# Phi's loads and phi's steps moved behind the first half of the second image tile

## The diff under test

The loads of phi, and all loads queued behind them, are sent when the rows of image tile 1 have been gathered, not those of image tile 0. Phi's steps are moved to later places in the list: `phi_squares` to `phi_norm` from behind the projections of groups 1 and 2 to behind the turn of group 3, the others further on. In the new order `phi_factor` stands ahead of `phi_root`; the two are on different engines, and the factor still waits for the root. All other steps keep their order. The load of `bf` gets a semaphore of its own, for which only `bias_out` waits.

```diff
@@ steps()
-        ("v", 1), ("turn0_h", 2), ("phi_squares",), ("qkv", 1, 2), ("turn0_l", 2), ("qkv", 1, 1), ("phi_sums",),
-        ("keys_out", 1), ("qkv", 2, 1), ("qkv_out", 1, 1), ("qkv", 1, 0), ("v_out", 1), ("phi_root",), ("qkv", 2, 2),
-        ("phi_factor",), ("regroup", 1, 0), ("v", 2), ("keys_out", 2), ("qkv_out", 2, 1), ("phi_spread",),
-        ("v_out", 2), ("qkv_out", 1, 0), ("phi_norm",), ("pair", 1, 0, 0), ("regroup", 1, 1), ("fine", 1),
-        ("mask", 1, 0, 0), ("qkv", 2, 0), ("phi_scale",), ("fine_out", 1), ("qkv_out", 2, 0), ("fuse", 0, 1),
-        ("pair", 0, 0, 2), ("fuse_out", 0, 1), ("stats0", 3), ("pair", 2, 0, 0), ("relu", 0, 0, 2), ("mix", 1, 0, 0),
-        ("mask", 2, 0, 0), ("rstd0", 3), ("pair", 3, 0, 0), ("mix_out", 1, 0, 0), ("phi_high",), ("join", 1, 0, 0),
-        ("norm0", 3), ("mix", 2, 0, 0), ("join_out", 1, 0, 0), ("mask", 3, 0, 0), ("turn0", 3), ("mix_out", 2, 0, 0),
-        ("phi_low",), ("fuse", 1, 1), ("turn0_h", 3), ("join", 2, 0, 0), ("turn0_l", 3), ("pair", 0, 0, 0),
...
+        ("v", 1), ("turn0_h", 2), ("qkv", 1, 2), ("turn0_l", 2), ("qkv", 1, 1), ("keys_out", 1), ("qkv", 2, 1),
+        ("qkv_out", 1, 1), ("qkv", 1, 0), ("v_out", 1), ("qkv", 2, 2), ("regroup", 1, 0), ("v", 2), ("keys_out", 2),
+        ("qkv_out", 2, 1), ("v_out", 2), ("qkv_out", 1, 0), ("pair", 1, 0, 0), ("regroup", 1, 1), ("fine", 1),
+        ("mask", 1, 0, 0), ("qkv", 2, 0), ("fine_out", 1), ("qkv_out", 2, 0), ("fuse", 0, 1), ("pair", 0, 0, 2),
+        ("fuse_out", 0, 1), ("stats0", 3), ("pair", 2, 0, 0), ("relu", 0, 0, 2), ("mix", 1, 0, 0), ("mask", 2, 0, 0),
+        ("rstd0", 3), ("pair", 3, 0, 0), ("mix_out", 1, 0, 0), ("join", 1, 0, 0), ("norm0", 3), ("mix", 2, 0, 0),
+        ("join_out", 1, 0, 0), ("mask", 3, 0, 0), ("turn0", 3), ("mix_out", 2, 0, 0), ("fuse", 1, 1), ("turn0_h", 3),
+        ("phi_squares",), ("join", 2, 0, 0), ("turn0_l", 3), ("phi_sums",), ("pair", 0, 0, 0), ("join_out", 2, 0, 0),
+        ("qkv", 3, 1), ("fuse_out", 1, 1), ("qkv", 3, 2), ("mask", 0, 0, 0), ("phi_factor",), ("qkv_out", 3, 1),
+        ("phi_root",), ("qkv", 3, 0), ("mix", 3, 0, 0), ("keys_out", 3), ("v", 3), ("phi_spread",), ("qkv_out", 3, 0),
+        ("phi_norm",), ("stats0", 4), ("mix_out", 3, 0, 0), ("pair", 0, 1, 2), ("join", 3, 0, 0), ("v_out", 3),
+        ("relu", 0, 1, 2), ("rstd0", 4), ("phi_scale",), ("mix", 0, 0, 0), ("join_out", 3, 0, 0), ("pair", 0, 0, 1),
+        ("norm0", 4), ("mix_out", 0, 0, 0), ("turn0", 4), ("floor", 0, 0, 1), ("join", 0, 0, 0), ("turn0_h", 4),
+        ("phi_high",), ("mix", 0, 2, 1), ("turn0_l", 4), ("pair", 1, 1, 2), ("mix_out", 0, 2, 1),
+        ("join_out", 0, 0, 0), ("v", 4), ("relu", 1, 1, 2), ("join", 0, 2, 1), ("v_out", 4), ("pair", 0, 1, 1),
+        ("join_out", 0, 2, 1), ("pair", 1, 0, 2), ("mask", 0, 1, 1), ("qkv", 4, 1), ("qkv", 4, 0), ("qkv_out", 4, 1),
+        ("qkv", 4, 2), ("floor", 1, 0, 2), ("mix", 0, 1, 0), ("qkv_out", 4, 0), ("keys_out", 4), ("pair", 1, 1, 1),
+        ("mix_out", 0, 1, 0), ("pair", 1, 0, 1), ("mask", 1, 1, 1), ("join", 0, 1, 0), ("relu", 1, 0, 1),
+        ("mix", 1, 2, 1), ("join_out", 0, 1, 0), ("phi_low",), ("stats", 1, 0), ("pair", 2, 0, 1),
...
@@ -438,6 +438,7 @@
 
         bank_full = [sem(f"bank_full{k}") for k in range(8)]
         bank_drained = [sem(f"bank_drained{k}") for k in range(8)]
+        bf_in = sem("bf_in")
         idx_in, tok_in, txt_in, square_in, phi_in_s, tern_in, attn_in, mask_in, layer1_in = (
             sem(n) for n in ("idx_in", "tok_in", "txt_in", "square_in", "phi_in", "tern_in", "attn_in", "mask_in",
                              "layer1_in"))
@@ -555,12 +556,12 @@
             sp.dma_start(w1_s, chunked(w1t, FC)).then_inc(tok_in, 16)
             sp.dma_start(w0_s, w0).then_inc(tok_in, 16)
             sp.dma_start(i_s, interp).then_inc(tok_in, 16)
-            sp.dma_start(bias_row[:, 1, :], bf.partition_broadcast(P)).then_inc(tok_in, 16)
+            sp.dma_start(bias_row[:, 1, :], bf.partition_broadcast(P)).then_inc(bf_in, 16)
 
             sp.dma_start(causal[:, :, :], causal_in).then_inc(mask_in, 16)
 
             for k, n in enumerate((EARLY, GP - EARLY)):
-                sp.wait_ge(gathered[0][0][k], 16 * n)
+                sp.wait_ge(gathered[0][1][k], 16 * n)
             sp.dma_start(phi_t, phi_turned).then_inc(phi_t_in, 16)
             sp.dma_start(scale_c[:, :], scale_in.partition_broadcast(P)).then_inc(phi_t_in, 16)
             sp.dma_start(phi_s, chunked(phi_in)).then_inc(phi_in_s, 16)
@@ -741,7 +742,7 @@
                 drained(act.copy(to, p[0:FC, :]), ("f", n))
 
             def do_level_out(n):
-                act.wait_ge(tok_in, 16 * 7)
+                act.wait_ge(tok_in, 16 * 6)
                 to, cols = (o2, 16 * NB) if n == 2 else (o1, 64 * NB)
                 p = await_fill(act, ("o", n))
                 drained(act.activation(to, p[0:64, 0:cols].rearrange("e (b n) -> e b n", b=NB), ACT.Identity,
@@ -1014,6 +1015,7 @@
 
             def do_bias_out():
                 p = await_fill(dve, ("w0f", 1))
+                dve.wait_ge(bf_in, 16)
                 drained(dve.tensor_tensor(bias_row[:, 1, :], p[:, 0:D], bias_row[:, 1, :], ALU.add), ("w0f", 1))
 
             def do_blend_out(k, v):
@@ -1380,7 +1382,7 @@
                 filled(mm, ("f", n))
 
             def do_level(n):
-                pe.wait_ge(tok_in, 16 * 7)
+                pe.wait_ge(tok_in, 16 * 6)
                 await_drain(pe, ("f", n))
                 f, w, count, cols = (f2, w2_s, 8, 16 * NB) if n == 2 else (f1, w1_s, 2, 64 * NB)
                 p = refill(pe, ("o", n))
```

## What the kernel has to compute

```python
h = tok(x, ...)                                   # gathers by idx0, idx1, idx2
h = concatenate([h, txt], axis=1)                 # 4 x 384 x 192
h = h + attn0(layernorm(h), W_attn, b_attn)       # 12 heads, causal, relu(scores)
h = h + soft_moe(layernorm(h), phi, scale, ...)   # below
h = h + attn1(layernorm(h), ...)                  # decay mask
h = h + ffn(layernorm(h), ...)                    # ternary weights

def soft_moe(x, phi, scale, w1, b1, w2, b2):      # 32 experts, 32 slots
    xn = l2norm(x, axis=2)
    phin = scale * l2norm(phi, axis=0)            # phi is 192 x (32*32)
    logits = einsum('bld,des->bles', xn, phin)
    d_w, c_w = softmax(logits, over slots), softmax(logits, over experts and slots)
    slots = einsum('bld,bles->besd', xn, d_w)
    eo = gelu(slots @ w1 + b1) @ w2 + b2
    return einsum('bkd,blk->bld', eo, c_w)
```

## Baseline

| what | value |
|---|---|
| time, median of 3 runs | 441.55 us (440.39 to 441.56) |
| the profiled execution's own time | 441.93 us |
| its span | 439.8 us |
| PE busy | 412.8 us, 94% |
| DVE busy | 269.4 us, 61% |
| ACT busy | 206.7 us, 47% |
| POOL busy | 159.8 us, 36% |

### Profiler output for the unedited kernel

How to read it: one execution, slowest core, us unless ns; L and a number is a source line. 1 busy time by engine, 2 the same in 40 slices (tenths; PEclk the granted TensorE clock), 3 DMA queues, 4 the chain that set the end, 5 groups by cost and what they waited for, 6 DMA issues and landing times.

```text
span 439.8 us, 9820 instructions
## 1 busy us (share of the span) xinstructions
PE 412.8 (94%) x3683; PEld 349.7 (80%) x3683; DVE 269.4 (61%) x677; ACT 206.7 (47%) x479; POOL 159.8 (36%) x167
## 2 busy tenths in 40 slices
PE   1898979999998999999999999999999999999997
PEld 1676847888663655658999999999999999999996
DVE  4374769688858888773443326232344167799994
ACT  2431556466525353745535444445351014748681
POOL 6777765000447576760000000000000012368883
PEclk9999989999999999999999999999999999999999
DMA  7103812300000000073788787777750000000011
GB/s 195 20 7 78 255 21 67 154 4 3 1 1 1 1 1 0 5 284 121 280 307 297 247 294 245 293 251 297 245 195 0 1 0 1 1 1 1 1 56 54
DMA packets 13705, 47.15 MB, mean 107 GB/s; under 512 B 3984, under 2 KB 8256, under 8 KB 9568
## 3 DMA queue, kind: packets, MB, share of 16 engines
q1 hardware_dynamic: 12288, 45.97, 30.1%
q0 software_dynamic: 1376, 0.59, 1.0%
HBM read 45.38 MB, written 1.18 MB: 106 GB/s over the span
## 4 chain that ended last, share of the span: by engine, by line
PE 66%; DVE 13%; POOL 10%; issue 5%; ACT 3%; DMA 1%; POOLq 0%; DVEq 0%; ACTq 0%
PE ps L1622 16%; PE ps L1341 14%; PE ps L1606 10%; PE ps L1640 7%; PE ps L1612 6%; POOL g L629 6%; PE ps L1516 3%; PE ps L1535 3%; PE ps L1572 2%; DVE sm L1211 2%; ACT ex L838 1%; DVE xn L1104 1%; POOL dw L666 1%; DVE ex L1190 1%; PE ps L1460 1%
## 5 line engine op out<-in xcount | busy, mean ns | idle before, releaser
L1241 DVE TENSOR_TENSOR eok<-ps,eb_s 32x192 f32<-32x192 f32 (+1 forms) x128 | 45.2, 353 | 84.2 <-PE ps L1622 82.7
L868 ACT ACTIVATE hT<-ps,eb_s 128x128 f32<-128x128 f32 x192 | 53.0, 377 | 53.7 <-PE ps L1612 53.6
L1622 PE MATMUL ps<-ew,hT 128*128 128x192 f32 x384 | 70.7, 334 | 0.7 <-ACT hT L868 0.7
L1622 PEld LDWEIGHTS ps<-ew,hT 128*128 128x128 f32 x384 | 61.5, 190 | 4.6 <-ACT hT L868 0.9
L698 POOL MEMSET q_l<- 64x768 f32 x1 | 0.7, 733 | 143.7 <-DVE eok L1241 143.7
L1606 PE MATMUL ps<-slotsT,ew 128*128 128x128 f32 x384 | 48.4, 276 | 0.2 <-issue 0.2
L1606 PEld LDWEIGHTS ps<-slotsT,ew 128*128 128x128 f32 x384 | 46.8, 192 | 0.6 <-issue 0.4
L629 POOL DMA_INDIRECT g<-in_x,idx_s x42 | 41.5, 989 | 14.0 <-issue 12.1
L666 POOL TENSOR_TENSOR dw<-ex,sm 128x512 f32<-128x512 f32 x24 | 24.7, 1050 | 33.5 <-DVE sm L1213 33.5
L1640 PE MATMUL ps<-eok,cwT 128*128 128x192 f32 x192 | 31.9, 326 | 0.0
L1640 PEld LDWEIGHTS ps<-eok,cwT 128*128 128x128 f32 x192 | 31.2, 190 | 0.0
(11 more groups left out here) (223 smaller groups left out, 919.2 us busy)
## 6 DMA issues: line engine op xcount, KB each, us to landing
ew<-in_ew SPq DMA_DIRECT2D x32, 1152.0 KB, 5.1
phi_s<-in_phi SPq DMA_DIRECT2D x1, 1024.0 KB, 9.7
out_tokens<-y_out SPq DMA_DIRECT2D x3, 288.0 KB, 2.2
phi_work<-in_phi_turned SPq DMA_DIRECT2D x1, 768.0 KB, 4.3
eb_s<-in_eb SPq DMA_DIRECT2D x4, 192.0 KB
fw_s<-in_fw SPq DMA_DIRECT2D x1, 768.0 KB, 8.9
g<-in_x,idx_s POOLq DMA_INDIRECT x42, 2.4
wa_s<-in_wa SPq DMA_DIRECT2D x1, 576.0 KB, 5.3
```

The lines of the kernel that those rows point to most:

```text
L868: inst = act.activation(hT[:, j % 2, P * m:P * m + P], ps[2 * (j % 2) + m // 3][:, P * (m % 3):P * (m % 3) + P], ACT.Gelu, bias=eb1_s[:, b ...
L1241: inst = dve.tensor_tensor(eok[NS * j:NS * j + NS, bass.ds(it, 1), b, :].rearrange("p k d -> p (k d)"), ps[4 + j % 2][NS * b:NS * b + NS, ...
L1622: mm = pe.matmul(ps[4 + e % 2][:, 0:D], hT[:, e % 2, P * m:P * m + P], ew2_s[e % RING][:, m, :], start=(m == 0), stop=(m == NC - 1))
```

## Timing with the edit

Slower: a run takes 2.4% more time than it did.

The changed kernel takes 452.37 us (median of 4 runs, 452.13 to 452.74) against 441.55 us before: a ratio of 1.0243, 95% interval 1.0218 to 1.0267. It is 10.8 us slower. The span of the profiled execution is 450.3 us against 439.8.

The account below looks back on a forecast made before the run. Bound taken: the rows of the second image tile. 2.4 us of waiting plus 1.84 to 3.68 us of spread, less 1 to 2 us gained, gave +2.2 to +5.1 us: 445.3 us, 8 in 10 between 442.0 and 448.5.

Parts of the forecast that it names:

- Phi's chain lies in the shadow of the gathers: Before the change, phi's steps from square root to spread, 53.67 to 61.27 us, run almost wholly beside the second tile's gathers.
- The loads lie off the path: The later loads of phi and those behind it, like the bf semaphore, were claimed not to affect the time.
- The wait and the spread cost 2.4 plus 1.84 to 3.68 us: TensorE between 61.3 and 76.5 us: 2.4 us waiting for table load, factors and diagonal, then 1.84 to 3.68 us of spread.
- Work done ahead gains 1 to 2 us, part of which may go to a half clock: Attention work queued behind phi (a pair, a mask, key copies) done during the wait for the gathers: 1 to 2 us gained.
- The sum of squares (1.75 us): Work added to VectorE between 61.3 and 76.5 us, where VectorE is already busy most of the time: 1.75 us.

## Review

### Why the prediction was wrong

The direction was right: slower. The size was not. The forecast was 445.3 us, 3.75 us more than before, with a range up to 448.5; the kernel took 452.37, 10.8 us more.

**The main cause.** In the old place phi's norm (squares, sums, root, factors, a diagonal, and the spread of the factors over all partitions by matmul) ran in the shadow of the gathers of the second image tile. Moved behind them it holds up TensorE and VectorE, which attention needs at that moment, with no wait left to hide it. And the wait that it left empty lowers TensorE's clock for the work behind. Taking away three things, the idle stretch of TensorE, the scaling beside a norm on VectorE, and phi's squares, sums, root, factors and diagonal, brings the kernel from 452.37 to 443.72 us, against 441.55 before, and the start of the second block's logits from 115.25 to 104.90 us (104.80 before). Of the 10.8 us that is 8.65 us. That kernel is not the change undone: it leaves out most of phi's norm, which the kernel before computes, and it keeps TensorE's clock at 1.00 from 57.6 to 61.3 us, where the kernel before has 0.54.

**"Phi's chain lies in the shadow of the gathers" held.** The last of the second tile's rows were regrouped at 60.89 us before and at 61.22 us after, without phi in front of them. "The loads lie off the path" held too: sent at the old time again, with all else as changed, the kernel took 452.15 us. That the separate semaphore for the `bf` load is off the path was not tried alone; both traces follow the gathers to their end.

**"The wait and the spread cost 2.4 plus 1.84 to 3.68 us" held in size.** The trace shows 1.81 us of waiting for the diagonal and 3.00 us of spread, 4.8 us in all. About 1.0 us of the spread is the clock, 0.64 over these 3.00 us: with only the scaling of phi made to wait, the spread ran at 1.00 and took 1.98 us. The wait had a second side: with the spread made to multiply a mask that is there from the start, TensorE still waited 1.15 us for the keys of the next group, which VectorE makes behind phi's factors and diagonal. That kernel took 453.14 us, no less, although the attention behind the spread started 2.32 us earlier: the gain went into a longer norm on VectorE (4.61 us against 3.31) and into a clock of 0.52 from 88 to 95 us, where the changed kernel has 1.00. With phi's squares, sums, root, factors and diagonal left out as well, 3.35 us came back (449.02 us).

**"Work done ahead gains 1 to 2 us, part of which may go to a half clock" failed: the clock took all of the gain, and 2.2 us more.** Of the work named, the pair ran ahead, at 56.31 us, and so did key copies, at 56.17 us. The pair's mask stands behind the regrouping in VectorE's order and started at 61.32 us, when the rows were there. And the spread, which had looked like a mere filler, had kept TensorE at work until 61.3 us: it ran at a clock of 0.54 itself, behind 3.27 us of waiting, and what followed ran at 1.00. Without it TensorE stood still from 57.26 to 61.56 us; then the granted clock was 0.50 (1.2 of 2.4 GHz) from 61.3 to 69.0 us, and 81 matmuls ran where 141 had. The turn of group 3, the transposes of the normed rows of the tile's first half, started at 71.87 us, 2.19 us later than before the change. With sixteen extra matmuls put into the wait the clock was 1.00 and the turn started at 68.21 us, 1.47 us earlier than before the change: the gain was there, and the clock cost 3.66 us (0.5 us of that is rows that landed earlier in this execution). The time came to 450.11 us, by the medians 2.3 us less, with one of four runs no faster. The forecast did not ask how long the low clock would last, nor what had ended it before. The Trainium skill, page "TensorE: Matmul & The Clock Gate", section "Part 1: The HAM clock gate (the "warmup" mystery)", says that the engine runs at 1.2 GHz after idling and at 2.4 GHz after staying busy; the trace agrees, with 0.50 and 1.00.

**Two terms were missing.** The sum of squares (1.75 us) was put on VectorE as busy time, but the forecast didn't ask what stands right behind it: the fuse's output, for which TensorE then waited 1.12 us. And GpSimd's scaling of phi was not in the sum at all. It ran from 85.73 to 90.41 us, just when VectorE normed group 4, the second half of the tile; the two operations, about 0.37 us each elsewhere, took 3.31 us, one of them 2395 ns. With the scaling made to wait for them they took 0.66 us, and the kernel 450.2 us, 2.2 us less by the medians, with one of four runs no faster; some of the profiled run's gain came from a spread at full clock, and 2.47 us from the stretch with the norm. The trace of the kernel before had a sign of it:

```profile
62.07 4.68 POOL L651 TENSOR_TENSOR phi_s<-phi_s,phi_work 128x1024 f32<-128x1024 f32 x2 [2.40 <-ACT phi_work L732]
...
65.87 0.91 DVE L1044 TENSOR_SCALAR veps<-mv 128x2 f32<-128x2 f32 x1
```

An operation of VectorE on 128x2 numbers took 0.91 us there and ended at 66.78 us, 0.03 us behind the scaling; in the changed kernel, with no scaling beside it, the same operation took 0.17 us. The Trainium skill, page "SBUF — State Buffer", section "🔬 SBUF: two separate sides", says that VectorE and GpSimd share one pair of ports as an exclusive lock: where both need it, the one that starts first holds it for its whole instruction and the other is blocked. The trace agrees in the ends: GpSimd's two multiplications ended at 88.10 and 90.42 us, and VectorE's two operations at 88.22 and 90.54 us. By what way the two engines meet, the runs don't show.

By the traces the terms are 2.7 (clock, from the transposes to group 3's turn), 1.4 (sums), 4.8 (root, factors, diagonal, spread) and 2.8 (scaling), less 0.5 at the start and 0.7 given back by the first logits: 10.5 us. The forecast had one of these four, the third, at about the right size; it had a gain of 1 to 2 us in place of the first, and nothing for the other two.

**What stays open.** With all three causes gone the kernel is still 1.0045 times (1.0029 to 1.0061) the one before, some 2 us. Its trace, of a run at 442.34 us, is 0.10 us late at the first logits; where the ten runs' median of 443.72 us loses the rest is not shown, only that the slower runs list a mean clock below 1.000. How the 8.65 us divide among the three causes is known from the traces better than from the times, as with the matmuls in the wait alone, and with the later scaling alone, one run in four gained nothing.

### What to carry to other kernels

Work that hides under a long wait can be free there whatever engines it uses; before it is moved out, look for what it runs beside in its new place, on every engine that it touches, and ask of each what stands next in that engine's order. A matmul that fills a wait can also decide at which clock TensorE does what follows: with the wait left empty the next 7.7 us ran at 0.50, so taking work out of a wait can cost more than the work. An engine with time to spare isn't free either: its long operations can stretch another engine's short ones several times, here 0.66 us to 3.31.

### What the runs showed of the hardware

- GpSimd's multiplications slow VectorE's norm by different amounts, depending on when they begin: 3.31 us when the first began 1.49 us ahead of the norm (85.73 and 87.22 us), 4.61 us when it began 0.17 us ahead (84.12 and 84.29 us), 0.66 us when they came behind it. Each of the norm's two operations ended 0.12 us behind the multiplication beside it, while the multiplications kept their length (4.67 to 4.69 us for two):

```profile
85.73 2.37 POOL L652 TENSOR_TENSOR phi_s<-phi_s,phi_work 128x1024 f32<-128x1024 f32 x1 [1.08 <-ACT phi_work L733]
87.22 1.00 DVE L1056 TENSOR_SCALAR xn<-h,mv,rstd 128x192 f32<-128x192 f32 x1
88.06 2.36 POOL L652 TENSOR_TENSOR phi_s<-phi_s,phi_work 128x1024 f32<-128x1024 f32 x1
88.14 2.40 DVE L1056 TENSOR_SCALAR xn<-h,mv,rstd 128x192 f32<-128x192 f32 x1
```

- In the changed kernel the granted clock dips a second time, to 0.87 over 76.5 to 90.0 us, where TensorE waits for phi's chain and for the norm; with all three causes gone it is 1.00 there.

```profile
76.50:90.00 13.50, 9.55 (x118) 6.29 (x118) 9.97 (x23) 7.01 (x14) 4.96 (x3) 0.87 0.04 10
```

This row of the changed kernel, busy time by the same stretches, has 118 matmuls where the kernel with all three gone has 284. The dip moves with the waits: with the spread freed of its wait it came behind the norm (0.52 from 88 to 95 us), and with phi's chain left out the kernel was 5.01 us ahead at the turn of group 4 but only 3.02 us ahead at the first logits. So a wait can be paid for once as a wait and again in the clock behind it, and a gain at one point of the trace can be lost further on.
